# Two decoder layers on one core: loading stacks part by part, and GpSimd's order of maxima and low parts

### Which function is being tuned?

```python
x = x + _L0_xattn_ref(_layernorm(x), ctx_768, ...)   # q = x @ Wq + bq; k, v from ctx_768
x = x + _L0_ffn_ref(_layernorm(x), ...)              # top-1 of 8 experts, capacity 100
x = x + _L1_xattn_ref(_layernorm(x), ctx_768, ctx_768, ...)
x = x + _L1_ffn_ref(_layernorm(x), ...)              # each of 8 experts takes its top 512 tokens, FF 1024
# attention: softmax(q @ k.T * 16 ** -0.5) @ v, per head; then @ Wo + bo
```

### What does the change do?

`stack_k` for the second layer, and `stack_q` for all blocks but the first, issue a part's load only once the part before it has landed. On GpSimd, in the units with `g == 1`, `max_parts(0)` stands ahead of the queries' `low_part()` rather than behind it; `max_parts(1)` stays behind it. In the two units whose key job comes late (`KJOB` with `kt` 8 and 9), `max_parts(1)` now stands ahead of the key job's low parts rather than behind them; in all other units the order is the same.

```diff
             def stack_k(layer, g):
                 for b, part in enumerate(KPART):
+                    if layer == 1 and b > 0:
+                        sp.wait_ge(s_kstack[g], 96 + 16 * b)
                     sp.dma_start(ks[HD * b:HD * (b + 1), 4 * g:4 * g + 4, :], ...).then_inc(s_kstack[g], 16)
...
                 for r, part in enumerate(QPART):
+                    if vb > 0 and r > 0:
+                        sp.wait_ge(s_qstack, 96 * vb + 16 * r)
                     sp.dma_start(Qs[HD * r:HD * (r + 1), q0:q0 + H * 512]..., ...).then_inc(s_qstack, 16)
...
-                if g == 1 and vb + 1 < NB:
-                    low_part()
                 if (vb, g) in KJOB and KJOB[vb, g][1] < 6:
                     low_part(KB[KJOB[vb, g][0]][1])
                 if more:
                     max_parts(0)
+                if g == 1 and vb + 1 < NB:
+                    low_part()
+                if more:
+                    max_parts(1)
                 if (vb, g) in KJOB and KJOB[vb, g][1] >= 6:
                     low_part(KB[KJOB[vb, g][0]][1])
-                if more:
-                    max_parts(1)
```

### What does the profiler show before the change?

One profiled execution on the slowest core, in us unless ns is written; L12 is line 12 of the kernel. 1 busy time (PEld: TensorE's weight loads), 2 busy tenths in 40 slices (PEclk: granted clock), 3 DMA queues, 4 the chain that ended last, 5 costly groups with the idle time before them and its releaser, 6 DMA issues.

```text
span 1806.5 us, 50943 instructions
## 1 busy us (share of the span) xinstructions
PE 1642.6 (91%) x21860; PEld 767.6 (42%) x21860; DVE 1260.1 (70%) x2832; ACT 1086.3 (60%) x2032; POOL 392.0 (22%) x945
## 2 busy tenths in 40 slices
PE   5699899989998999899999999998999972599997
PEld 3334344434344444344344434443444421376665
DVE  3288788978797889788888888997889815422211
ACT  3147677766776777677777777776777860112221
POOL 5012110220222022202321231022000201133432
PEclk8679999999999999999999999999999985699999
DMA  6930300030004001522030031004000012034431
GB/s 132 138 71 2 54 19 20 3 54 3 19 2 60 2 4 29 82 30 35 19 37 3 3 46 33 2 2 78 2 3 13 14 53 87 24 83 128 107 106 21
DMA packets 55833, 73.40 MB, mean 41 GB/s; under 512 B 5482, under 2 KB 48369, under 8 KB 55474
## 3 DMA queue, kind: packets, MB, share of 16 engines
q1 hardware_dynamic: 49464, 61.75, 17.8%
q0 software_dynamic: 6144, 8.39, 2.6%
HBM read 50.47 MB, written 19.66 MB: 39 GB/s over the span
## 4 chain that ended last, share of the span: by engine, by line
PE 78%; DVE 8%; issue 7%; ACT 3%; POOL 3%; DMA 1%; POOLq 0%; SPq 0%; DVEq 0%
PE ps L849 18%; PE ps L867 18%; PE ps L821 17%; PE ps L1078 6%; PE ps L1097 6%; PE ps L686 5%; DVE max_of_chunks L1393 5%; ACT probs_or_context L1185 2%; PE ps L832 1%; POOL parts L539 1%; PE ps L706 1%; PE ps L727 1%; PE ps L877 1%; ACT query_stack L1172 1%; DVE ln_stats L1314 1%
## 5 line engine op out<-in xcount | busy, mean ns | idle before, releaser
L1393 DVE TENSOR_REDUCE max_of_chunks<-ps 128x1 f32<-128x401 f32 x2048 | 1048.1, 568 | 239.2 <-PE ps L821 229.2
L1185 ACT ACTIVATE probs_or_context<-ps 128x512 f32<-128x512 f32 (+1 forms) x1664 | 885.5, 598 | 338.6 <-PE ps L849 333.2
L821 PE MATMUL ps<-key_stack,query_stack 96*32 96x401 bf16 x8192 | 725.5, 345 | 23.7 <-issue 18.6
L849 PE MATMUL ps<-query_stack,key_stack 99*32 99x512 bf16 x6528 | 665.3, 385 | 18.3 <-issue 10.7
L867 PE MATMUL ps<-probs_or_context,values_and_ones 128*32 128x512 f32 (+1 forms) x3328 | 452.5, 607 | 3.2 <-issue 2.4
L821 PEld LDWEIGHTS ps<-key_stack,query_stack 96*32 96x32 bf16 x8192 | 244.0, 96 | 386.7 <-DVE max_of_chunks L1393 247.3
L849 PEld LDWEIGHTS ps<-query_stack,key_stack 99*32 99x32 bf16 x6528 | 198.7, 97 | 252.7 <-ACT probs_or_context L1185 97.4
L591 POOL TENSOR_TENSOR max_parts<-zero_column,max_work 128x4 bf16<-128x4 f32 (+1 forms) x96 | 20.0, 208 | 840.8 <-DVE max_work L1398 840.8
L867 PEld LDWEIGHTS ps<-probs_or_context,values_and_ones 128*32 128x32 f32 (+1 forms) x3328 | 91.6, 110 | 69.8 <-ACT probs_or_context L1185 18.2
L1078 PE MATMUL ps<-query_stack,key_stack 128*128 128x512 f32 x256 | 114.2, 600 | 0.7 <-ACT query_stack L1274 0.7
L1279 ACT ACTIVATE key_stack<-ps,bias_columns 128x512 f32<-128x512 f32 x64 | 44.0, 687 | 117.4 <-PE ps L1078 117.4
(11 more groups left out here) (167 smaller groups left out, 907.6 us busy)
## 6 DMA issues: line engine op xcount, KB each, us to landing
key_stack<-in_L_ffn_W_dram SPq DMA_DIRECT2D x16, 1024.0 KB, 8.5
query_stack<-q_parts_scratch SPq DMA_DIRECT2D x48, 256.0 KB, 9.2
key_stack<-k_parts_scratch SPq DMA_DIRECT2D x48, 200.1 KB, 8.9
q_parts_scratch<-parts SPq DMA_DIRECT2D x24, 256.0 KB, 2.6
k_parts_scratch<-key_stack SPq DMA_DIRECT2D x2, 1200.8 KB, 11.0
k_parts_scratch<-parts SPq DMA_DIRECT2D x9, 256.0 KB, 2.9
out_dram<-x_resident SPq DMA_DIRECT2D x4, 512.0 KB, 8.2
normed_tokens_scratch<-x_normed SPq DMA_DIRECT2D x4, 512.0 KB, 3.5
```

The source lines that it names most:

```text
L821: ins = pe.matmul(ps[c0:c0 + COLS, bank, 0:MC], Qs[0:MAXROW, q0 + c0:q0 + c0 + COLS], ks[0:MAXROW, h, m0:m0 + MC], start=True, stop=True, ...
L849: ins = pe.matmul(ps[c0:c1, SCB + bank, :], ks[0:ROWS, h, kt * P + c0:kt * P + c1], Qs[0:ROWS, q0:q0 + 512], start=True, stop=True, tile_p ...
L1185: act.activation(probs[0:r, par, j, :], ps[0:r, SCB + bank_of(4 * kt + j)[0], :], ACT.Exp, scale=SCALE).then_inc(s_exp, 1)
L1393: dve.tensor_reduce(mpart[:, r, (n - first) // 4, n % 4:n % 4 + 1], ps[:, bank_of(n)[0], 0:MC], AX.X, ALU.max).then_inc(s_mx, 1)
```

### What were the times without the change?

| | before |
|---|---|
| median of three runs | 1808.54 us (1807.59 to 1808.65) |
| the profiled execution: its own time; span | 1808.24 us; 1806.5 us |
| granted TensorE clock, mean over the span | 0.943 |
| busy: PE; DVE; ACT; POOL | 91%; 70%; 60%; 22% of the span |
| chain that ended last: PE; DVE; issue; ACT; POOL; DMA | 78%; 8%; 7%; 3%; 3%; 1% |
| PE waiting for POOL's split maxima (L832 <- L595) | 20.2 us in 17 waits, longest 2.1 us |
| PE waiting with no releaser shown ("issue"), at L821; at L849 | 18.6 us in 2, longest 13.6; 10.7 us in 4, longest 3.5 |
| loads of query stacks: number, KB each, issue to landing | 48, 256.0 KB, 4.5 / 9.2 / 13.9 us (min, median, max) |
| loads of key stacks: number, KB each, issue to landing | 48, 200.1 KB, 3.7 / 8.9 / 17.2 us |

### What did the forecast say?

TensorE was taken to set the pace in the middle of the kernel; 14.7 us (split maxima) + 15 (stops behind loads) + 5 (clock) = 35 us, 32 kept, giving 1776 us, range 1760 to 1795.

### Faster or slower?

Change in run time: -2.9%.

The kernel takes 1755.14 us, the median of four runs (1752.35 to 1756.37), against 1808.07 us: a ratio of 0.9711, 95% interval 0.969 to 0.9732, or 52.9 us less. That is faster than the whole range that was given. The page of the profiled execution after the change: the span, the busy times, the chain of waits by engine, and the loads of the query stacks with their median time to landing.

What follows compares the result with a forecast made beforehand.

Steps and rivals of the forecast that it cites:

- Both mechanisms: TensorE idle in the middle of the kernel: waiting for GpSimd's split maxima, and stopping behind bursts of six stack loads.
- the price of the clock behind the stops: After each TensorE stop the granted clock is low; ten fewer stops give back perhaps 5 us more.
- The split maxima: GpSimd splits maxima behind both low parts; TensorE waits 2.10 us in seven units, 14.7 us of 20.2 us saved.
- The stops behind the stack loads: TensorE stops of 4.95, 3.52, 2.97, 3.22 and about 2.4 us behind blocks' six-load bursts; 15 us taken off.
- The loads were stretched: Loading a stack in sequence takes perhaps 27 us instead of 15, off the path: it is wanted over 40 us later.
- The forecast's reading: At 380.8 us TensorE stops 4.95 us with no engine to wait for, its instructions queueing behind the six-load burst.
- the window of 0.76 over 5 us: Granted clock of 0.76 after the longest stop, the one of 4.95 us at 380.8 us behind a stack burst.
- The 3 us kept back for ScalarE and VectorE running close behind: Of the 35 us summed, only 32 counted, since ScalarE and VectorE run close behind TensorE.

### Why was the prediction wrong?

The forecast was 1776 us, 1760 to 1795, and the kernel took 1755.14. Both mechanisms that it named are there, and about in the sizes given; the step that failed is the price of the clock behind the stops, put at 5 us, where the granted clock shows about 19 us lost.

**The split maxima, 14.7 us forecast, 17.0 us measured.** GpSimd split the maxima of the next unit's first two heads only behind both low parts of the queries, and TensorE stood for 2.1 us in each of seven units. With the new order these waits fell from 20.2 to 3.2 us. The forecast left out the two units with a late key job, where another split also moved ahead. With the new order alone the kernel took 27.2 us less.

**The stops behind the stack loads, 15 us forecast, 18.1 us measured.** TensorE ran out of instructions while six parts of a query stack were loaded at once: a block of instructions comes about every 8 us, and none came in the 20.5 us that hold most of one such burst. Each of the six stops ended 2.6 to 3.6 us after the next block had begun to come. Part by part, three came in 28 us, and all stops behind loads were gone. With the loads part by part alone the kernel took 33.2 us less. The loads were stretched from about 16 to 26 us a stack, which cost nothing, as forecast: nothing waited for a stack.

The forecast's reading, that instructions queue behind the burst, is right for the bursts into the stack and wrong as a rule. Bursts of 18 copies from DRAM to DRAM kept the queue busy for 18 us and the kernel took 1755.39 us, no stop; the same parts loaded once more into the on-chip stack, six at once, took it to 1787.23 us with four long stops. So it is the loads into the stack, whose 1 KB packets took 0.165 us rather than 0.046, in a burst of six: three at once and then three, with packets of 0.15 us in two bursts of some 7 us, gave 1753.65 us and no stop. The Trainium skill's page "DMA: Bandwidth & Descriptors", section "Queues, rings and completion order", says that each DMA engine takes turns between its queues, packet by packet. By that rule alone no burst should hold a block up for long; the copies between DRAM buffers agree (blocks 7.8 us apart within the burst), the stack loads do not (none in 20.5 us). The same page of the Trainium skill, under "Back-pressure in remote DMA", tells of writes that stall at their destination and with them the engine's other queues. That would fit the slow packets, but it is said of copies between cores, and no run here shows where they stall: this stays open.

**The clock, 5 us forecast, about 19 us measured.** This is the term that was mis-sized. In the units of the kernel before, the granted clock fell to the lower of its two levels, 1.2 instead of 2.4 GHz, in eleven places: right behind six of the seven waits of 2.1 us, and behind five of the six stops. Each fall lasted 3.41 us in the trace's clock record, 37.5 us in all. After the change it does not fall there at all. The first such fall, in two windows of the kernel before (length, busy us by engine, granted clock, DMA share, GB/s):

```profile
188.00:193.00 5.00, 2.90 (x46) 1.70 (x42) 2.06 (x5) 1.91 (x5) 3.12 (x11) 0.81 0.48 158
193.00:198.00 5.00, 5.00 (x69) 2.35 (x61) 3.87 (x9) 4.22 (x8) 0.00 (x0) 0.85 0.71 100
```

A mean of 0.81 and one of 0.85 over 5 us each are 5 x 0.19 + 5 x 0.15 = 1.7 us of full-speed work lost, in a stage where TensorE is busy nearly all the time. Eleven of these are 19 us. The rows that the forecast rests on are of one block, where the 2.1 us wait happened to be followed by no fall, and it put half a microsecond on each of ten stops; the window of 0.76 over 5 us that it read is by itself a loss of 1.2 us. The Trainium skill's page "TensorE: Matmul & The Clock Gate", section "HAM oscillation — how this bites in real kernels", describes this cost for waits of some 3 to 5 us; here waits of 2.1 us, a small share of a unit of 41 us, were followed by a fall in six places of seven. It is not a fixed price of such a wait: with the loads part by part and GpSimd's order as before, the same seven waits were followed by a fall in three places. What decides between the two is not shown, so which stops cost a fall is in part luck, and a forecast could give only a range for it.

**The 3 us kept back for ScalarE and VectorE running close behind: nothing.** 17.0 + 18.1 + 18.8 us make 53.9 us, and 52.9 us were measured. TensorE's idle time was saved whole, as far as these sums show.

The main cause, then: TensorE sets the pace of the units, and 35 us in which it stood still (17 us for GpSimd's maxima, 18 us for want of instructions behind the bursts of query stack loads) were taken away, and with them some 19 us that it had lost behind them at half clock. The part-by-part loading of the second layer's key stacks adds nothing to that: with these at once and the rest as changed the kernel took 1753.1 us.

### What carries over to other kernels?

Where TensorE sets the pace, a short wait costs its length and often, not always, part of the next microseconds at the lower clock; read the granted clock in windows behind every repeated wait before pricing it. Where TensorE stops with no releaser shown, look whether blocks of instructions arrived in the stretch before; if none did, shorten the burst of loads into on-chip memory that runs there, as long as what it loads is not needed soon. An engine far from busy (GpSimd, 22% here) still holds up the busiest one when its short jobs stand in an order that puts the urgent behind the patient.

### What had not been expected of the hardware

- One part of a stack alone, 256 KB into 16 partitions, landed 4.3 us after its issue, with packets of 0.046 us (median). Six at once went at 114 GB/s with packets of 0.165 us, three at once at 112 to 114 GB/s with packets of 0.15 us; 18 copies to DRAM at once went at 256 GB/s with packets of 0.046 us.
- TensorE went on for 15 to 21 us after the last block of instructions had come before it stopped (361.2 to 380.8 us in the kernel before; 190.8 to 206.5 and 875.1 to 892.0 us with GpSimd's order alone), in which it ran some 410 to 510 instructions, about two blocks of 256. A gap between blocks is not enough to tell: gaps of 15.3 us, with the key stacks at once, and of 15.4 and 16.4 us, in the kernel before, stopped nothing; gaps of 14.8 and 14.1 us there, each right behind another of some 13 us, were followed by stops of 2.4 and 1.0 us.
- Whether a burst stopped TensorE seems to hang on when the next block was due. With GpSimd's order alone, the bursts that began at 371, 544 and 1217 us let one through some 4 us after their start, and no stop followed; those at 196, 880 and 1052 us let none through until near their end, and each was followed by a stop of 4 us or more. The seventh, at 712 us, let one through as well, but a burst of key stack loads ran into it, no block came for the next 13.4 us, and a stop of 2.0 us followed. No run set the moment of a block by itself.
